# Experts' norm weight and bias applied in the copy of each tile's turned rows, and the tile tables built in pieces

**Profiler page.** The page is one execution under the profiler, slowest core; times in us unless marked ns, Lnnn a source line. Parts: engine busy times, 40 slices in busy tenths (PEclk is TensorE's granted clock), DMA queues, the critical chain, the costliest instruction groups (busy, mean ns, idle before and its releaser), DMA issues.

```text
span 1170.0 us, 26843 instructions
## 1 busy us (share of the span) xinstructions
PE 1042.0 (89%) x6730; PEld 906.9 (78%) x6731; DVE 650.4 (56%) x2561; ACT 723.3 (62%) x2142; POOL 662.8 (57%) x612
## 2 busy tenths in 40 slices
PE   4778998889999888998769899999999999999990
PEld 2746777777777776777648889999999999999990
DVE  5336787878878787877745622222222222227765
ACT  1256777677677777767545455555555555558883
POOL 0012267776876677786646556666665555555551
PEclk8579999999999999999958899999999999999995
DMA  7001012211222121111021222322222222256755
GB/s 296 5 32 37 37 65 65 69 50 48 73 73 64 61 71 55 47 49 36 31 61 42 64 72 82 119 80 79 79 82 73 72 71 71 69 175 234 276 199 226
DMA packets 50441, 102.05 MB, mean 87 GB/s; under 512 B 12461, under 2 KB 30903, under 8 KB 50129
## 3 DMA queue, kind: packets, MB, share of 16 engines
q1 hardware_dynamic: 31104, 58.93, 16.0%
q0 software_dynamic: 16832, 34.12, 8.4%
q10 hardware_dynamic: 2448, 8.39, 1.8%
HBM read 57.70 MB, written 44.60 MB: 87 GB/s over the span
## 4 chain that ended last, share of the span: by engine, by line
PE 69%; DVE 13%; issue 6%; ACT 4%; POOL 2%; DVEq 1%; DMA 0%; POOLq 0%; ACTq 0%; SPq 0%
PE psum L444 65%; ACT arena L756 4%; PE psum L447 4%; DVE arena L1166 2%; POOL slots_dram L1589 1%; DVE arena L1195 1%; DVE arena L1126 1%; POOL arena L1550 1%; DVE arena L1523 1%; DVE arena L1171 1%; DVE t_all L1230 1%; DVE mi L1280 1%; DVE arena L1514 0%; DVE arena L1139 0%; DVE arena L1275 0%
## 5 line engine op out<-in xcount | busy, mean ns | idle before, releaser
L756 ACT ACTIVATE arena<-psum 128x128 f32<-128x128 f32 (+4 forms) x647 | 272.8, 455 | 348.2 <-PE psum L447 230.8
L444 PE MATMUL psum<-arena 128*128 128x256 f32 (+3 forms) x2104 | 417.6, 337 | 19.4 <-DVE arena L1140 8.5
L1632 POOL DMA_INDIRECT y_dram<-arena x270 | 272.2, 1008 | 198.6 <-issue 112.7
L444 PEld LDWEIGHTS psum<-arena 128*128 128x128 f32 x2104 | 338.5, 197 | 54.7 <-issue 12.4
L1589 POOL DMA_INDIRECT slots_dram<-xn,pos x256 | 259.3, 1013 | 78.6 <-issue 78.6
L444 PEld LDWEIGHTS psum<-w_all,arena 128*128 128x128 f32 x2160 | 263.4, 193 | 7.4 <-issue 0.4
L444 PE MATMUL psum<-w_all,arena 128*128 x2160 | 264.0, 276 | 0.0
L756 ACT ACTIVATE arena<-psum,arena 128x256 f32<-128x256 f32 x540 | 235.3, 474 | 12.3 <-PE psum L444 8.1
L1475 DVE TENSOR_TENSOR arena<-psum,b_all 128x256 f32<-128x256 f32 x135 | 57.3, 425 | 254.3 <-PE psum L444 252.9
L1550 POOL TENSOR_TENSOR arena<-arena,m_half 128x1 f32<-128x1 f32 (+2 forms) x48 | 94.6, 1971 | 139.2 <-DVE arena L1114 104.4
L444 PE MATMUL psum<-wkc,arena 128*128 128x256 f32 (+1 forms) x512 | 115.0, 360 | 0.0
(11 more groups left out here) (167 smaller groups left out, 1000.8 us busy)
## 6 DMA issues: line engine op xcount, KB each, us to landing
arena<-slots_dram SPq DMA_DIRECT2D x135, 132.0 KB, 2.1
arena<-y_dram SPq DMA_DIRECT2D x30, 512.0 KB, 4.5
arena<-in_x SPq DMA_DIRECT2D x16, 512.0 KB, 4.0
t_all<-in_xt SPq DMA_DIRECT2D x16, 512.0 KB
out_dram<-arena ACTq DMA_DIRECT2D x15, 512.0 KB, 3.8
y_dram<-arena POOLq DMA_INDIRECT x270, 2.3
w_all<-in_w SPq DMA_DIRECT2D x2, 2048.0 KB, 13.2
slots_dram<-xn,pos POOLq DMA_INDIRECT x256
```

The costliest lines, as they stand in the source:

```text
L444: return nc.tensor.matmul(o, lhsT, rhs, start=start, stop=stop)
L756: return nc.scalar.activation(o, i, f, **kw)
L1632: g.indirect_dma_start(y_dram, bass.IndirectOffsetOnAxis(ap=XS[q][:, j, P:P + 1].bitcast(U32), axis=0), YS[q][:, j, :], None, bounds_check ...
```

**Old kernel.**

| | before |
|---|---|
| time, median of three runs | 1172.12 us (1169.77 to 1176.71) |
| profiled execution, its own time | 1171.79 us |
| its span | 1170.0 us |
| granted TensorE clock, mean | 0.942 of full |
| TensorE matmul busy | 1042.0 us (89%) |
| VectorE busy | 650.4 us (56%) |
| ScalarE busy | 723.3 us (62%) |
| GpSimd busy | 662.8 us (57%) |

**Computes.**

```python
# t: tokens after both attentions, normalised; 16 * 1024 tokens of 128
logits = xt @ Wr + br
weights, top_idx = top 2 of softmax(logits), scaled to sum 1
xn = (xt - mean) * rsqrt(var + 1e-5)                    # over the 128 channels
xe = xn * ln_g[e] + ln_b[e]                             # per expert
h = gelu(xe @ W1[e] + b1[e])                            # 128 -> 512
y = h @ W2[e] + b2[e]                                   # 512 -> 128
out = sum of weights * y over the token's two experts
```

**Modification.** The experts' bias b1, norm weight and norm bias lie side by side in one weight field of six columns per expert. VectorE copies these six columns for each tile, three tiles ahead, into a ring of four buffers, with a register load of its own; ScalarE's copy of the turned rows takes the weight as scale and the norm bias as bias, and GELU takes b1. The 32 products of W1 with the norm bias (64 matmul instructions in the trace), the scaling of W1 and the sum of the biases are gone. The table of the early tiles is found ahead of the turn before last of VectorE, placed ahead of the last turn, and its counts per expert are formed behind tile 6. The table of the late tiles is worked out in five pieces behind tiles 8 to 12, and not around tile 7. VectorE's loop over rounds starts at round 2.

```diff
@@ -36,6 +36,8 @@
 EXPERTS = 8
 HIDDEN = 512
 CHUNKS = HIDDEN // P
+AFF = CHUNKS + 2
+AFF_RING = 4
 SLOTS = 256
 SUB = SLOTS // P
 REGION = TOKENS + SLOTS
...
@@ -60,8 +62,7 @@
 CONSTS = [("ident", P), ("gavg", P), ("blockmask", P), ("headmask", HEADS), ("tri", P), ("iota16", 2 * EXPERTS),
           ("region0", EXPERTS), ("upto8", EXPERTS * EXPERTS), ("tile_no", EARLY)]
 WEIGHTS = [("w0", 3 * P), ("wqkv", 3 * P), ("wvT", P), ("wout", P), ("bv", 1), ("bqkv_row", 3 * P),
-           ("bout_row", P), ("wr", EXPERTS), ("br_row", EXPERTS), ("ln_gT", EXPERTS), ("ln_bT", EXPERTS),
-           ("b1", EXPERTS * CHUNKS)]
+           ("bout_row", P), ("wr", EXPERTS), ("br_row", EXPERTS), ("affine", EXPERTS * AFF)]
 
 
 def columns(fields):
...
@@ -176,7 +177,7 @@
 
         used[0] = 0
         W1C = [cut(HIDDEN) for _ in range(2)]
-        B1C = [cut(CHUNKS) for _ in range(2)]
+        AFC = [cut(AFF) for _ in range(AFF_RING)]
         XT = [cut(SLOTS) for _ in range(2)]
         H = [tiles(cut(CHUNKS * SLOTS), CHUNKS) for _ in range(2)]
         YS = [tiles(cut(SLOTS), SUB) for _ in range(RING)]
...
@@ -659,18 +658,7 @@
                 if im[1]:
                     b_key_value(0)(*im[1])
 
-            def before(i):
-                if i == 3:
-                    pe.wait_ge(b1_ready, 1)
-                if i == 1:
-                    pe.wait_ge(ffn_in, 48)
-                    for e in range(EXPERTS):
-                        for c in range(CHUNKS):
-                            k = e * CHUNKS + c
-                            last = mm(PC[:, k:k + 1], w1_all[:, e, c * P:(c + 1) * P], W["ln_bT"][:, e:e + 1])
-                    last.then_inc(lnb_psum, 1)
-
-            turns(pe, turn_body, IMAGES + 1, before)
+            turns(pe, turn_body, IMAGES + 1)
 
 
             PX, PH, PY = psum[:, 0, :], [psum[:, b, 0:SLOTS] for b in PH_BANKS], [psum[:, 5, :], psum[:, 6, :]]
...
@@ -727,6 +715,7 @@
             b_kv_out(*last_image)
             c_router(*before_last)
             pe.wait_ge(tab_ready, 1)
+            pe.wait_ge(ffn_in, 48)
             rows_in(*at(0)(0))
             b_output(*last_image)
             c_ranks(*before_last)
...
@@ -928,14 +917,7 @@
                 if im[2]:
                     b_query(*im[2])
 
-            def before(i):
-                if i == 2:
-                    act.wait_ge(lnb_psum, 1)
-                    for e in range(EXPERTS):
-                        last = act_of(w1_all[:, e, :], w1_all[:, e, :], ACT.Copy, scale=W["ln_gT"][:, e:e + 1])
-                    last.then_inc(w1_scaled, 1)
-
-            turns(act, turn_body, IMAGES + 3, before)
+            turns(act, turn_body, IMAGES + 3)
 
 
             PX, PH = psum[:, 0, 0:SLOTS], [psum[:, b, 0:SLOTS] for b in PH_BANKS]
...
@@ -944,16 +926,18 @@
                 act.wait_ge(px, t + 1)
                 if some(CHUNKS * (t - 1)):
                     act.wait_ge(h_psum, CHUNKS * (t - 1))
-                act_of(XT[q % 2], PX, ACT.Copy).then_inc(xt_ready, 1)
+                act.wait_ge(affine_ready, t + 1)
+                affine = AFC[q % AFF_RING]
+                act_of(XT[q % 2], PX, ACT.Identity, bias=affine[:, CHUNKS + 1:AFF], scale=affine[:, CHUNKS:CHUNKS + 1]
+                       ).then_inc(xt_ready, 1)
 
             def gelu(t, r, q):
                 p = q % 2
                 if some(t - 1):
                     act.wait_ge(y_psum, t - 1)
-                act.wait_ge(w1_ready, t + 1)
                 for c in range(CHUNKS):
                     act.wait_ge(h_psum, CHUNKS * t + c + 1)
-                    act_of(H[p][:, c, :], PH[c], ACT.Gelu, bias=B1C[p][:, c:c + 1]).then_inc(h_ready, 1)
+                    act_of(H[p][:, c, :], PH[c], ACT.Gelu, bias=AFC[q % AFF_RING][:, c:c + 1]).then_inc(h_ready, 1)
 
             def tile(ahead):
                 if ahead(2):
...
@@ -1382,30 +1366,39 @@
                 chain(v.tensor_tensor(upto[:, :, :], bc(n, EXPERTS, 1), tiles(C["upto8"], EXPERTS), ALU.mult))
                 chain(v.tensor_reduce(o, upto[:, :, :], AX.X, ALU.add))
 
-            def early_tiles():
-
-
-                e_at, skip, number = e_of[:, :], skip_of[:, :], C["tile_no"]
+            def find_early():
+
+
                 add_up(cum[:, :], fits[:, :])
-                chain(v.tensor_tensor(behind[:, :, :], bc(number, EXPERTS, 2), bc(cum[:, :], EARLY, 1), ALU.is_ge))
-                v.tensor_reduce(e_at, behind[:, :, :], AX.X, ALU.add)
+                chain(v.tensor_tensor(behind[:, :, :], bc(C["tile_no"], EXPERTS, 2), bc(cum[:, :], EARLY, 1), ALU.is_ge))
+                chain(v.tensor_reduce(e_of[:, :], behind[:, :, :], AX.X, ALU.add))
+
+            def place_early():
+
+
+                e_at, skip = e_of[:, :], skip_of[:, :]
                 chain(v.tensor_tensor(mine[:, :, :], behind[:, :, :], bc(fits[:, :], EARLY, 1), ALU.mult))
                 chain(v.tensor_reduce(skip, mine[:, :, :], AX.X, ALU.add))
-                chain(v.tensor_tensor(skip, number, skip, ALU.subtract))
+                chain(v.tensor_tensor(skip, C["tile_no"], skip, ALU.subtract))
                 chain(v.tensor_scalar(row_of[:, :], e_at, float(REGION), None, ALU.mult))
                 chain(v.scalar_tensor_tensor(row_of[:, :], skip, float(SLOTS), row_of[:, :], ALU.mult, ALU.add))
                 v.tensor_copy(row_tab[:, 0:EARLY], row_of[:, :])
                 v.tensor_copy(e_tab[:, 0:EARLY], e_at)
-                chain(v.tensor_tensor(behind[:, :, :], bc(C["iota16"][:, 0:EXPERTS], EARLY, 1), bc(e_at, EXPERTS, 2),
-                                      ALU.is_equal))
-                chain(v.tensor_reduce(start[:, 0:EXPERTS], behind[:, :, :].rearrange("p i e -> p e i"), AX.X, ALU.add))
-                v.tensor_tensor(avail[:, 0:EXPERTS], start[:, EXPERTS:2 * EXPERTS], start[:, 0:EXPERTS], ALU.subtract)
                 dv.drain().then_inc(tab_ready, 1)
 
-            def find_late():
-
-
-                e_at, skip, number = e_of[:, 0:LATE], skip_of[:, 0:LATE], C["tile_no"][:, 0:LATE]
+            def count_early():
+
+
+                taken = late_behind.rearrange("p i e -> p (i e)")[:, 0:EARLY * EXPERTS]
+                taken = tiles(taken, EARLY)
+                chain(v.tensor_tensor(taken, bc(C["iota16"][:, 0:EXPERTS], EARLY, 1), bc(e_of[:, :], EXPERTS, 2), ALU.is_equal))
+                chain(v.tensor_reduce(start[:, 0:EXPERTS], taken.rearrange("p i e -> p e i"), AX.X, ALU.add))
+                chain(v.tensor_tensor(avail[:, 0:EXPERTS], start[:, EXPERTS:2 * EXPERTS], start[:, 0:EXPERTS],
+                                      ALU.subtract))
+
+            def count_late():
+
+
                 rows_of_experts()
                 count_tiles(0.498, fits[:, :])
                 chain(v.tensor_tensor(avail[:, EXPERTS:2 * EXPERTS], fits[:, :], start[:, EXPERTS:2 * EXPERTS],
...
@@ -1414,24 +1407,29 @@
                 add_up(cum2[:, EXPERTS:2 * EXPERTS], avail[:, EXPERTS:2 * EXPERTS])
                 chain(v.tensor_scalar(cum2[:, EXPERTS:2 * EXPERTS], cum2[:, EXPERTS:2 * EXPERTS],
                                       cum2[:, EXPERTS - 1:EXPERTS], None, ALU.add))
-                chain(v.tensor_tensor(late_behind[:, :, :], bc(number, 2 * EXPERTS, 2), bc(cum2[:, :], LATE, 1),
-                                      ALU.is_ge))
-                v.tensor_reduce(e_at, late_behind[:, :, :], AX.X, ALU.add)
+
+            def find_late():
+                number = C["tile_no"][:, 0:LATE]
+                chain(v.tensor_tensor(late_behind[:, :, :], bc(number, 2 * EXPERTS, 2), bc(cum2[:, :], LATE, 1), ALU.is_ge))
+                chain(v.tensor_reduce(e_of[:, 0:LATE], late_behind[:, :, :], AX.X, ALU.add))
+
+            def skip_late():
                 chain(v.tensor_tensor(late_mine[:, :, :], late_behind[:, :, :], bc(avail[:, :], LATE, 1), ALU.mult))
-
-            def place_late():
-
-
-                e_at, skip, row = e_of[:, 0:LATE], skip_of[:, 0:LATE], row_of[:, 0:LATE]
-                chain(v.tensor_reduce(skip, late_mine[:, :, :], AX.X, ALU.add))
-                v.tensor_tensor(skip, C["tile_no"][:, 0:LATE], skip, ALU.subtract)
-                chain(v.tensor_tensor(late_behind[:, :, :], bc(C["iota16"], LATE, 1), bc(e_at, 2 * EXPERTS, 2),
+                chain(v.tensor_reduce(skip_of[:, 0:LATE], late_mine[:, :, :], AX.X, ALU.add))
+                chain(v.tensor_tensor(skip_of[:, 0:LATE], C["tile_no"][:, 0:LATE], skip_of[:, 0:LATE], ALU.subtract))
+
+            def start_late():
+                chain(v.tensor_tensor(late_behind[:, :, :], bc(C["iota16"], LATE, 1), bc(e_of[:, 0:LATE], 2 * EXPERTS, 2),
                                       ALU.is_equal))
                 chain(v.tensor_tensor(late_mine[:, :, :], late_behind[:, :, :], bc(start[:, :], LATE, 1), ALU.mult))
-                chain(v.tensor_reduce(row, late_mine[:, :, :], AX.X, ALU.add))
+                chain(v.tensor_reduce(row_of[:, 0:LATE], late_mine[:, :, :], AX.X, ALU.add))
+
+            def place_late():
```

(84 more changed lines are left out.)

**Estimate beforehand.** The prediction took TensorE to set the pace nearly everywhere; gains of 11.9 us (head), 3.3 us (early table) and 5 us (late table) summed to 20 us, so 1152 us, range 1146 to 1159 us.

**Outcome.** The kernel now needs 0.65% less time.

The change makes the kernel a little faster: 1165.35 us (median of five runs, 1163.76 to 1166.51) against 1172.12 us (1164.48 to 1176.71); the ratio is 0.9935, interval 0.9909 to 0.996. That is 6.8 us, where 20 us were forecast, and outside the forecast range. The profiled execution took 1165.35 us with a span of 1163.5 us, the one before 1171.79 us with 1170.0 us.

What follows compares the result with a forecast made beforehand.

Steps and rivals of the forecast that it cites:

- The head: Start of the kernel: 64 bias matmuls on TensorE from 37.01 us for 13.65 us go away; about 11.9 us gained.
- The new copy per tile at no cost: Every tile: the new copy and the biased row copy meet engines with idle time while TensorE is full; no cost.
- The forecast's own way to end slower: Every tile: affine copy with register load makes VectorE or ScalarE late, 0.25 us in 135 tiles, 1186 us; slower 0.03.
- The late table: Between 660 and 680 us: 8 us lost before; pieces of 2 to 3 us behind single tiles instead; net 5 us.
- the half that the buffers should hide: Tiles with late-table pieces: five pieces overrun TensorE by about 6 us, of which the double buffers hide half.
- The early table: Table work from 580.25 to 587.99 us, ahead of a residual addition: 4.8 us gained, 1.5 us charged, net 3.3 us.

**Why the prediction was wrong.**

The forecast was 1152 us, a gain of 20 us; measured were 1165.35 us, a gain of 6.8 us. The main cause of the small gain is VectorE's third register load per tile (a load of the tile's expert number from a table in SBUF). The six-column copy of bias, norm weight and norm bias brought it along, and in the last two dozen tiles, which also combine images, it made VectorE slower than TensorE: 7.7 us of the gain were lost there, and none once that one load was taken out. Of the 13.7 us by which the gain in the traces (6.5 us) fell short of the forecast's sum (20.2 us), 7.7 us are this stretch, 3.3 us the late table, 2.2 us the early table and 0.5 us the head.

**The head: right.** The forecast took 11.9 us for the 64 matmuls, 13.65 us long, that stood in TensorE's order at 37.01 us. The first image's addition came 11.4 us earlier (this is called the lead here: the start of the same VectorE instruction in the old trace less that in the new), and with the head work taken out of the old kernel alone (but for one matrix product and one scaling; it leaves out the norm bias and most of the norm weights) the time fell from 1173.03 to 1161.07 us, 12.0 us. Here work in an engine's fixed order, with nothing else due, came back one for one: in that kernel's trace the lead was 9.8 to 11.6 us over sixteen images and 11.6 us at the last tile. Such leads scatter at the head from 9.1 to 12.5 us between traces of kernels that are the same up to there, so the agreement is no closer than that.

**The new copy per tile at no cost: this step failed.** The forecast said that the six-column copy and the biased copy of the turned rows meet engines with idle time while TensorE is full. It looked at the windows around 700 us, where TensorE is full and VectorE a quarter busy, and took them for all tiles. It is true for the tiles from 15 to 108, over which the lead stays at 14.2 us. It is false for the last stretch, where VectorE also combines half an image per tile. Before, VectorE had 1 us to spare per tile there, which the trace showed as its wait for TensorE (22.8 us in 22 tiles). The change adds a load from the table, two follow-up instructions and a small copy in the queue's order. Even with every load at its usual 0.3 us a tile then takes 3.59 us, hardly under TensorE's 3.73 us. And 13 of the 63 loads in tiles 110 to 131 took over 0.5 us, up to 1.42 us, 9.3 us in all above the median, and now nothing hides them: the mean tile is 4.13 us. The lead fell from 14.2 to 6.5 us. In these tiles the slow loads came only with three or more loads per tile; the third load thus took the slack and brought the slow loads, and no run parts the two. With the W1 copy reusing the number that the six-column copy had loaded, so two loads and all copies as they were, the tile went back to 3.73 us, nothing was lost in the stretch, and the kernel took 1159.78 us; with an unused fourth load it took 1181.72 us (one run). The forecast's own way to end slower named this mechanism, 0.25 us in each of 135 tiles; it came as 0.40 us in each of 21 tiles. The forecast asked whether it holds everywhere and not where VectorE's slack is smallest.

**The late table: right in direction, but 1.7 us and not 5 us; the half that the buffers should hide is the part that failed.** The forecast said 8 us lost before and 3 us still lost after. Against nine tiles at 3.73 us, the stretch from tile 6 to tile 15 lost 7.7 us before and 6.0 us after. The lead grew by 7.1 us when the block left tile 7 (12.5 to 19.6 us), and then the pieces behind tiles 8 to 12 gave 5.4 us back. A VectorE tile with its piece takes 4.3 to 5.6 us there, against TensorE's 3.73 us; the five together take 24.7 us and overrun by 6.0 us, just as the forecast had it, but the double buffers hid 0.6 us of that and not half. What the pieces did take away is time at the lower clock. From 640 to 700 us TensorE waited for VectorE's W1 copy 4.3 us before and 4.4 us after; but before, one of the waits was 3.0 us long and the granted clock behind it 0.50 for 4 us (the matmuls of one tile took 6.9 us and not 3.8), and after the change it was 1.00 throughout. Of the 6.0 us still lost, 3.5 us were again the third load: with two loads in tiles 0 to 15 as well, the stretch took 36.1 us in place of 39.6 us, which makes this term 5.2 us, and the kernel took 1154.49 us. That this is near the 1152 us of the forecast is of little weight, as that kernel is not the one forecast. With the pieces put together in one block (the early table's counting of 2.5 us with them) that stretch took 47.2 us and the kernel 1174.97 us, no less than the old one. So the pieces are needed, but mostly to make up for work that the same change put there.

**The early table: 3.3 us forecast, about 1 us arrives.** At the last image's addition the lead had grown by 2.7 us, and the finding that was moved a turn earlier cost 2.4 us there in full, not the 1.5 us charged. Between that addition and tile 1 another 1.7 us went. Three six-column copies, each with its load, now stand ahead of the addition and end after TensorE is ready: TensorE waited 1.5 us for the W1 copy behind them and 0.7 us for the addition, and then ran at a granted clock of 0.50 from 614 to 618 us, where the old kernel had 1.00 at the same work (629 to 633 us). With the number reused there, too, the lead grew by 2.1 us more from image 12 to tile 1; that the copies and not only their loads cost time was not isolated. With the early table in one run again the kernel took 1167.76 us, 2.4 us more, in runs that scatter by 9.5 us.

Sum by the traces: 11.4 (head) + 1.1 (early table and the copies ahead of tile 0) + 1.7 (late table) - 7.7 (last stretch) = 6.5 us, the difference of the two spans.

**What to carry to other kernels.**

An engine's slack is a figure of each stage: before adding something "cheap" to every tile, find the stage in which that engine waits least, and subtract there. Count the queue's work with the engine's: a copy of 0.17 us that needs a number from a table brought 0.30 us of load and 0.32 us of follow-ups and gaps, and none of it shows as busy time. Keep the register for the next use instead of loading it again; that alone took the median from 1165.35 to 1159.78 us when done in the last stretch, and to 1154.49 us when done in tiles 0 to 15 too. And look at the clock behind a wait as well as at the wait: around the late table 4.4 us of waiting in five parts cost less than 4.3 us in two.

**What the runs showed of the hardware.**

A register load from the table in SBUF took VectorE's queue 0.30 us in the median and, with its two follow-ups (0.19 us and 0.02 us) and the gaps, 0.62 us from the start of one load to the start of the next where two stand back to back (median of 23 in the kernel with an unused fourth load). Loads for one statement over 1045 to 1140 us, least/median/most in ns, before and then after:

```profile
L1471 DVEq TENSOR_LOAD <-e_tab x25: 297/303/499, 1048.4 to 1138.6; - x25
```

```profile
L1468 DVEq TENSOR_LOAD <-e_tab x23: 298/306/1340, 1047.4 to 1133.9; - x23
```

The Trainium skill, "Runtime: NRT & Kernel Launch", section "Instruction fetch mechanics", puts a register load from HBM at some 200 ns for each register and calls it a round trip. The table here lies in SBUF, and its loads took 0.30 us in the median; no run here loads a register from HBM.

What was not expected is the spread. In tiles 110 to 131 (21 tiles), 13 of 63 loads took over 0.5 us with three loads per tile, 12 of 84 with four, and none of 42 with two, before the change as well as in the kernel that reuses the register. The kernel before moved 232 GB/s over 1045 to 1140 us, and the one with two loads 252 GB/s over 1040 to 1118 us, so the amount of transfers alone does not slow them. The moment seems to matter. In this stretch ScalarE's queue writes an image of 512 KB to the output every other tile. All 13 slow loads of the changed kernel began between 1.7 us before the first packet of such a write and that packet. Of its loads that began in the last 1.2 us before one, 10 of 11 were slow; with an unused fourth load 9 of 9; in the kernel before, and in the one that reuses the register, a single load fell there, and it was not slow. So with two loads per tile VectorE's loads mostly miss these moments. This is read off the traces; no run moved the writes, so that they are the cause is not shown, and why a load would be slow then stays open. Outside tiles 110 to 131 single loads of 0.52 to 0.77 us occur with two loads per tile as well.
